# Layer-0 attention as one straight program over four pairs of batches, with transposed gates and circulant sums

## The diff under test

The loop becomes one straight program in which the eight batches, two at a time, are merged by stage numbers. A later pair's stages are numbered so that they begin before the earlier pair's last stages. `h` gets a second buffer, the normalised tokens get a copy `XN`, and waits count on from the semaphore values of earlier turns.

The gates are computed with features on partitions: 16 transposes fill four banks, the product with `mix_w` is 512 columns wide, the bias enters in the sigmoid, and the mixed values come out in the layout that the product with `out_w` takes, without transposes back. The circulant sums move from behind the convolution to behind the gate product, 512 columns wide. GpSimd takes over the copies that finish `SB`, the copy of half of `XN`, and the addition of `out_b`. The first loads are `h`, and the weights are awaited in two groups.

```diff
+def merge_turns(batch, when, turns):
+    running = {(turn, k): batch(k, turn) for turn in range(turns) for k in range(STREAMS)}
+    due = {(turn, k): (when(k, turn, next(running[turn, k])), turn, k) for turn, k in running}
+    while due:
+        turn, k = min(due, key=due.get)
...
-        circ = s.sb("circ", [P, NT, P])
+        circ = s.sb("circ", [P, 2 * NT - 1, P])
...
-        H = two("h1t", [P, NT, C])
+        H = [two(f"h1t{i}", [P, NT, C]) for i in range(2)]
+        XN = two("xn1", [P, NT, C])
...
+        UNIT = TURN + 2 * NT + 2
+        GATES = UNIT + NH2 + 2
+        PERIOD = GATES + 8 - CONV
+        def when(k, turn, stage):
+            return PERIOD * turn + stage
...
-                    yield 0
-                    sp.dma_start(H[k][:, :, :], rows(d["h0"], b)).then_inc(w.h_in, 16)
+                    if turn:
+                        yield UNIT + 5 - PERIOD
+                        sp.dma_start(H[turn % 2][k][:, :, :], rows(d["h0"], b)).then_inc(w.h_in, 16)
...
-                        sp.wait_ge(w.h_out, 48)
-            s.clear([x for w in sig for x in w.all])
...
     # VectorE: the first normalisation of the next pair
+                    yield UNIT + 18 - PERIOD
+                    dve.wait_ge(w.h_in, past.h_in + 16)
+                    norm_stats(dve, order, h, st, mv, w.mv_ready, NT)
+                    yield GATES + 1.7 - PERIOD
...
     # GpSimd
+                    nc.gpsimd.tensor_tensor(h[:, :, :], h[:, :, :], outb[:, None, :].to_broadcast([P, NT, C]), ALU.add)
...
+                        yield TURN + 2 * j - 0.2
+                        pool.wait_ge(w.sa_ready, past.sa_ready + j + 1)
+                        nc.gpsimd.tensor_copy(sb[:, :, 1:5:3, :], sa[:, :, 3, None, :].to_broadcast([P, NH, 2, HD]))
+                        nc.gpsimd.tensor_copy(sb[:, :, 2, :], sa[:, :, 5, :]).then_inc(w.sb_ready, 1)
...
     # TensorE, behind the convolution
-                            for j in (2 * half, 2 * half + 1):
-                                for t in range(NT):
-                                    last = nc.tensor.matmul(psO[:, C * (j % 2):C * (j % 2) + C], circ[:, (t - j) % NT, :], xp[:, t, :, 0:HD], ...)
...
     # TensorE, gates
+                    for c in range(2):
+                        yield GATES + 2 + c / 4
+                        for q in range(4):
+                            last = nc.tensor.matmul(psA[:, c, :], mixw[:, q, P * c:P * c + P], catT[:, q, :], start=(q == 0), stop=(q == 3))
+                    for c in range(2):
+                        yield GATES + 3 + c
+                        for t in range(NT):
+                            last = nc.tensor.matmul((psO, psX)[c][:, :], xn[:, t, P * c:P * c + P],
+                                                    circ[:, (-t) % NT:(-t) % NT + NT, :].rearrange("p j n -> p (j n)"), ...)
+                    yield GATES + 7
+                    pe.wait_ge(w.m_ready, past.m_ready + 2)
+                    for c in range(2):
+                        for j in (2 * c, 2 * c + 1):
+                            for i in range(2):
+                                last = nc.tensor.matmul(psA[:, c, C * (j % 2):C * (j % 2) + C], MIXT[k][:, i, P * j:P * j + P], outw[:, i, :], ...)
```

The convolution of a later turn waits until the `h` additions of the turn before have read `psA`:

```diff
+                    if turn:
+                        pe.wait_ge(w.h_ready, past.h_ready - 1)
```

More of the change, by code:

```diff
@@ L161, in _ @@
                 sp.wait_ge(blanked, 64)
+def merge_turns(batch, when, turns):
[3 more added lines that the diff above has]
+        turn, k = min(due, key=due.get)
+        try:
+            due[turn, k] = (when(k, turn, next(running[turn, k])), turn, k)
+        except StopIteration:
+            del due[turn, k]
 def layer0_attention(nc, d):
@@ L221, in layer0_attention @@
         GL = two("gl", [P, NT, C])
[L222 to L230, removed]
+        CXT = [x[:, 0:2, :] for x in LO]
+        CATT = [e[:, :, :].rearrange("p q (c n) -> p (q c) n", n=T) for e in EX]
+        GATE = [x[:, :, :].rearrange("p (c j) n -> p c (j n)", c=2) for x in LE]
+        MIXT = [x[:, :, :].rearrange("p (c j) n -> p c (j n)", c=2) for x in GL]
         SC = [e[0:2 * GR, 1, 512:512 + T] for e in EX]
@@ L234, in layer0_attention @@
         PSX = [s.ps(f"psX1_{k}", [P, 512]) for k in range(STREAMS)]
[L236 to L242, removed]
+        units = [("window", w) for w in range(NWIN)] + [("global", j) for j in range(NT)]
@@ L262, in _ @@
             def _(sp):
[L263 to L270, removed]
@@ new lines, in _ @@
+                for o, i in [(outb[:, :], d["out_b"].partition_broadcast(P)), (wgt[:, :], d["wgt"]),
+                             (mixw[:, :, :], d["mix_w"].rearrange("(c p) n -> p c n", p=P)),
+                             (outw[:, :, :], d["out_w"].rearrange("(c p) n -> p c n", p=P)),
+                             (rt[:, :, :], d["rt"].rearrange("(c p) r -> p c r", p=P))] + [
+                                 (circ[:, i, :], d["circ"][:, (-i) % NT, :]) for i in range(2 * NT - 1)]:
+                    sp.dma_start(o, i).then_inc(rest_in, 16)
@@ L288, in _ @@
                     nc.vector.memset(gT[KS:KS + 3, :, :], 1.0)
[L290 to L301, removed]
@@ new lines, in _, with batch, turned @@
+                merge_turns(batch, when, TURNS)
+            @block.scalar
+            def _(act):
+                def batch(k, turn):
+                    w, past = sig[k], Past(turn)
+                    psA, psO, psX, xT, catT, xp = PSA[k], PSO[k], PSX[k], XT[k], CATT[k], XP[k]
+                    yield GATES + 0.6 - PERIOD
+                    act.wait_ge(w.mv_ready, past.mv_ready + 1)
+                    if turn >= 2:
+                        act.wait_ge(w.x1_ready, past.x1_ready - NT)
+                    nc.scalar.activation(SD[k][:, :], MV[k][:, :, 1], ACT.Sqrt, bias=eps[:, 0:1]).then_inc(w.sd_ready, 1)
+                    yield CONV - 1.5
+                    act.wait_ge(w.xn_ready, past.xn_ready + 2)
+                    if turn:
+                        act.wait_ge(w.bct_psum, past.bct_psum)
+                    nc.scalar.copy(XN[k][:, 0:2, :].rearrange("p t (h d) -> p t h d", d=HD), xp[:, 0:2, :, 0:HD]).then_inc(w.xc_ready, 1)
+                    yield CONV + 1
+                    act.wait_ge(w.ct_psum, past.ct_psum + 1)
+                    nc.scalar.copy(CXT[k], psA[:, 0, :].rearrange("p (c t) -> p c t", c=2)).then_inc(w.ct_ready, 1)
+                    def turned(f, dst):
+                        act.wait_ge(w.ta_psum, past.ta_psum + f + 1)
+                        nc.scalar.copy(dst, psX[0:KS, :].bitcast(BF16).rearrange("p (h t) -> p h t", t=P)).then_inc(w.ta_ready, 1)
+                    yield GTURN + 0.8
+                    act.wait_ge(w.gt_ready, past.gt_ready + 1)
+                    if turn:
+                        act.wait_ge(w.ov_turned, past.ov_turned)
+                    nc.scalar.copy(GA[k][:, :, 0:3, :], GP[k][:, :, None, 0:HD].to_broadcast([P, NH, 3, HD])).then_inc(w.ga_hi, 1)
+                    for half in range(2):
+                        yield GTURN + half / 2 + 1.7
+                        turned(half, GT[k][0:KS, 8 * half:8 * half + 8, :])
+                    for j in range(NT):
+                        yield TURN + 2 * j - 0.5
+                        x = xp[:, j, :, 0:HD]
+                        act.wait_ge(w.ta_psum, past.ta_psum + 2 * j + 2)
+                        nc.scalar.copy(SA[k][:, :, 0:3, :], x[:, :, None, :].to_broadcast([P, NH, 3, HD])).then_inc(w.hi_ready, 1)
+                        for half in range(2):
+                            yield TURN + 2 * j + half + 0.5
+                            turned(2 * j + half + 2, AT[k][:, 8 * half:8 * half + 8, P * j:P * j + P])
+                    if turn:
+                        act.wait_ge(w.m_ready, past.m_ready)
+                    for i in range(NH2):
+                        yield UNIT + i
+                        act.wait_ge(w.s_done, past.s_done + i + 1)
+                        if i >= 2:
+                            act.wait_ge(w.pv_done, past.pv_done + i - 1)
+                        elif turn and i == 1:
+                            act.wait_ge(w.sc_out, past.sc_out)
+                        nc.scalar.activation(EX[k][:, i % 2, :], psA[:, :, :].rearrange("p q n -> p (q n)"), ACT.Exp,
+                                             scale=HD ** -0.5).then_inc(w.exp_done, 1)
+                        if i == 1:
+                            yield UNIT + 1.5
+                            act.wait_ge(w.ng_psum, past.ng_psum + 1)
+                            nc.scalar.copy(NGT[k][:, :], psX[:, 0:T // 2].bitcast(BF16)).then_inc(w.ng_ready, 1)
+                    yield GATES - 0.8
+                    act.wait_ge(w.pv_done, past.pv_done + NH2 - 1)
+                    act.wait_ge(w.cat_psum, past.cat_psum + 1)
+                    nc.scalar.copy(catT[:, 0, :], psA[:, 0, :]).then_inc(w.cata_ready, 1)
+                    yield GATES + 0.5
+                    act.wait_ge(w.pv_done, past.pv_done + NH2)
```

(203 more changed lines are left out.)

690 lines of the change are left out of this document (238 added, 452 removed).

## The program it belongs to

```python
local  = sliding_window_attention(xn)            # windows of 128, stride 64, 16 heads of 16
glob   = compressed_global_attention(xn, memory, conv_w, conv_b)   # 64 convolved + 64 learned tokens
bcast  = information_broadcast(xn)               # roll-and-add: a circulant matrix over the tokens
gate   = sigmoid(concat([local, glob], -1) @ mix_w + mix_b)
mixed  = gate * local + (1.0 - gate) * glob + bcast
h      = h + mixed @ out_w + out_b               # xn = layernorm(h); x1 = layernorm(h) follows
```

## Baseline

| what | value |
|---|---|
| median of three runs | 3958.7 us (3956.8 to 3961.78) |
| the profiled execution's own time | 3960.39 us |
| its span in the profile | 3958.7 us |
| TensorE matmul busy | 3334.8 us, 84% |
| VectorE busy | 1788.1 us, 45% |
| ScalarE busy | 1665.2 us, 42% |
| GpSimd busy | 359.8 us, 9% |
| mean granted TensorE clock | 0.926 of full speed |

### Its profile

One profiled execution on the slowest core, in us unless ns is written; L12 is line 12 of the kernel. 1 busy time (PEld: TensorE's weight loads), 2 busy tenths in 40 slices (PEclk: granted clock), 3 DMA queues, 4 the chain that ended last, 5 costly groups with the idle time before them and its releaser, 6 DMA issues. The chain is left out here.

```text
span 3958.7 us, 60135 instructions
## 1 busy us (share of the span) xinstructions
PE 3334.8 (84%) x22539; PEld 2210.2 (56%) x22539; DVE 1788.1 (45%) x5223; ACT 1665.2 (42%) x3914; POOL 359.8 (9%) x368
## 2 busy tenths in 40 slices
PE   2868768686999999998999999998799995997990
PEld 1646556573666666665565555565455453665660
DVE  3656556555666667763445444444234342000002
ACT  0534445353766676554455444454143331221210
POOL 3000000001112211210000000000001011000006
PEclk9888979798999999999999999999899997998995
DMA  6010000103222112113000000000101000212206
GB/s 222 9 44 2 31 21 20 31 11 105 50 54 52 50 50 53 48 40 117 27 4 25 27 27 25 20 9 21 61 27 33 11 17 16 101 55 78 88 11 180
DMA packets 150111, 185.26 MB, mean 47 GB/s; under 512 B 26993, under 2 KB 122524, under 8 KB 148800
## 3 DMA queue, kind: packets, MB, share of 16 engines
q1 hardware_dynamic: 142144, 166.48, 13.8%
q0 software_dynamic: 7680, 14.75, 1.4%
HBM read 92.27 MB, written 54.69 MB: 37 GB/s over the span
## 5 line engine op out<-in xcount | busy, mean ns | idle before, releaser
L1240 ACT ACTIVATE E<-sm,nm 128x256 f32<-128x256 f32 (+1 forms) x512 | 240.2, 472 | 246.7 <-DVE nm L1178 246.4
L1325 PE MATMUL psR<-zT,wqk 128*128 128x512 f32 x512 | 248.7, 610 | 1.1 <-ACTq L1221 1.1
L2640 DVE TENSOR_TENSOR eo<-psO,b 128x256 f32<-128x256 f32 x64 | 27.2, 425 | 492.3 <-PE psO L2610 492.3
L2629 ACT ACTIVATE hT<-psA,b 128x512 f32<-128x512 f32 x128 | 88.0, 687 | 332.5 <-PE psA L2599 332.5
L2599 PE MATMUL psA<-xT,w 128*128 128x512 f32 x512 | 226.6, 601 | 1.3 <-ACT xT L2621 1.3
L2610 PE MATMUL psO<-w,hT 128*128 128x256 f32 x1024 | 225.3, 381 | 1.6 <-ACT hT L2629 1.6
L2610 PEld LDWEIGHTS psO<-w,hT 128*128 128x128 f32 x1024 | 193.2, 190 | 30.9 <-ACT hT L2629 3.2
L549 ACT ACTIVATE E<-psA 128x1024 f32<-128x1024 f32 x176 | 179.9, 1024 | 62.0 <-PE psA L679 35.3
L2176 POOL DMA_INDIRECT disp_dram<-x,put x64 | 63.4, 991 | 1538.0 <-DVE put L2296 1520.9
L1178 DVE CUSTOM_DVE_ANT_0 sm<-psS,mask 128x256 f32<-128x256 f32 (+1 forms) x512 | 169.6, 387 | 65.3 <-PE psS L1342 42.7
L1534 PE MATMUL psR<-uT,wkv 128*128 128x384 f32 x512 | 194.6, 505 | 2.7 <-ACT wkv L1694 2.7
(11 more groups left out here) (382 smaller groups left out, 6885.1 us busy)
## 6 DMA issues: line engine op xcount, KB each, us to landing
qk<-rot SPq DMA_DIRECT2D x512, 64.0 KB, 2.0
w<-ew_dram SPq DMA_DIRECT2D x16, 1024.0 KB, 8.9
h<-h_dram SPq DMA_DIRECT2D x24, 512.0 KB, 5.3
disp_dram<-blank SPq DMA_DIRECT2D x4, 2048.0 KB, 15.7
x<-x_dram SPq DMA_DIRECT2D x16, 512.0 KB, 4.3
xd<-disp_dram SPq DMA_DIRECT2D x8, 1024.0 KB, 5.4
eo_dram<-eo SPq DMA_DIRECT2D x8, 1024.0 KB, 6.6
h_dram<-h_emb SPq DMA_DIRECT2D x8, 512.0 KB, 5.8
```

Of the source, the lines that this page charges most:

```text
L1240: last = nc.scalar.activation(E[:, k, q, 2 * P - w:], sm[:, k, q, 2 * P - w:], ACT.Exp, bias=nm[:, k, q:q + 1], scale=-1.0, accum_out=rs[: ...
L1325: last = nc.tensor.matmul(ps, w, zT[:, b % 2, c, :], start=(c == 0), stop=(c == 1))
```

## Expected

TensorE was taken to bound this part, busy 163.8 of 215.1 us in the second pass. Seams 66, gates 28 and start 10, less 14 us of losses, gave 90 us saved: 3869 us, within 3835 to 3908 us.

## Measured

Change in run time: -4.1%.

The changed kernel takes 3795.6 us (median of 4 runs, 3794.8 to 3800.7) against 3957.8 us for the kernel before in the same comparison: a ratio of 0.9593, 95% interval 0.9576 to 0.9609, or 162 us less. The forecast was 3869 us within 3835 to 3908: the direction was right, the size was far too small.

The account below looks back on a forecast made before the run.

Parts of the forecast that it names:

- The seams between two pairs: Between loop passes: 22 us saved at each of three seams, 66 us, by overlapping the next pair's load, normalisation and convolution.
- The gates: In each of four pairs' gates: 5 us of idle time and 2 us of transposes saved, 28 us in all.
- only moved: Circulant sums in the gates: they cost as many columns as before and fill the wait for sigmoid and mix.
- the convolution's latency is no longer filled: Behind the convolution, without the circulant sums: a loss, booked with GpSimd's copies at 3.5 us a pair, about 14 us.
- GpSimd's copies: Between the split and second transposes, where TensorE is busy: with the convolution's latency, 3.5 us lost a pair, about 14 us.
- The start: At the start all weights are awaited before `h` is loaded; loading `h` first saves about 10 us, once.
- The clock: At a pass's start TensorE's clock of 0.50 to 0.68 should rise too; nothing counted for it.
- The strongest way to a slower kernel: GpSimd's copies and in-order waits stall the split, 32 us a pair: net 24 us lost, 3983 us; slower by over 0.2%: 0.04.

## Review

### Why the direction was right and the gain was nearly twice the forecast

The main cause of the outcome is that TensorE, which bounds this part, no longer stands idle between and inside the pairs: its idle time in the part fell from 219 to 101 us, and its work became 41 us shorter, partly by 320 instructions fewer of 7360 and partly by a higher granted clock (0.87 to 0.93). The measured 159 us in the part divide as follows.

- **The seams between two pairs**, the largest share. Forecast: 22 us at each of three, 66 us, because the load, the normalisation and the idle share of a pair's tail (its second normalisation and the router's scores) disappear. Measured: with the stages put back one behind the other, in the changed kernel, it took 50 us more in all (45.5 in the part). The end of the loop's pass (stores awaited, barrier, load of `h`) is worth about 28 us more; that comes from comparing two kernels without overlap, with and without the loop, in which 29.3 and 19.9 us lie between a pair's last product and the next pair's first transpose, and was not run by itself. Together about 73.5 us. The mechanism was right. The forecast left the tail's 8 us of TensorE work in the sum; it went into a wait of the next pair's head, from its first transposes to those of `SB` (22.6 us with it, 23.3 without).
- **The gates.** Forecast: 7 us a pair, 28 us (5 us of idle time and 2 us of transposes), with the circulant sums "only moved", and in a further term a loss because the convolution's latency is no longer filled. This term was mis-sized, and it is the main step that failed: in the kernel before with the gates alone changed the part took 48.6 us less, 12.2 a pair, with that loss already taken off (14 us of sums left the head, the stretch from the convolution to the second transposes, and it became 9 us shorter). The gates themselves took the 14 us in and did not get longer: in the second pair of the changed kernel TensorE's idle time there fell from 9.7 to 1.3 us and its other work by 6.5 us, 4.0 of them transposes back. The forecast named the mechanism, sums that fill the wait of the sigmoid and the mix, but took only 5 us off for it. With 10.5 us of these products left out of the changed kernel, the gates became just 2.2 us shorter. TensorE then stood idle for 6.7 us; an estimated 3.6 of them come from GpSimd's addition of `out_b`, which the change placed beside the mix and which lengthened three VectorE steps from 0.69 to 2.57, 1.09 and 1.99 us. Moved work that lands in a wait counts with its full length, not as "only moved".
- **GpSimd's copies.** Forecast: with the convolution's latency, 14 us lost, since TensorE is busy for 108.7 of 127.0 us there. This step failed. With the copies back on VectorE the kernel took 3797.2 us against 3795.6, no difference. TensorE does wait for GpSimd, 11.4 us in four pairs, but it waits 11.6 us less for VectorE ahead of the other transposes. The forecast booked the new wait and not the old one: its row of 127 us had mixed two stages. In the split, up to the first scores, VectorE was busy for 41.8 of 44.9 us and TensorE for 31.6; in the units behind it (scores, exponentials, values) TensorE was busy for 64.1 of 66.0 us and VectorE for 34.8.
- **The negated limits.** The change also moved the step that turns the softmax limits from ahead of the first scores to behind them. It was not in the forecast at all, a term put at nothing without a reason. With the step put back the kernel took 18 us more (15 in the part), and TensorE's wait of 2.7 us for the limits came back.
- **The start.** Forecast: 10 us for loading `h` ahead of the weights. The first load of the part to the first convolution transpose took 23.8 us before and 12.8 after: 11 us, as forecast.
- **The clock.** The forecast saw 0.50 to 0.68 at a pass's start and counted nothing. With the gap there filled by useless products, the kernel before took 11 us less, 3943.2 against 3954.4 us.

Added up, 73.5 + 48.6 + 15 + 11 are 148 of the 159 us; the clock is in these terms and not beside them. The other 11 us were not traced to a cause. Some 7 of them lie in the split: from the kernel with the gates alone changed to the changed one without overlap it became 21.7 us shorter in four pairs, and the limits account for 14.4. Some 3 of the 162 us lie outside the part.

The strongest way to a slower kernel, a split stalled by the in-order waits and GpSimd, did not come about: the split is 5 us shorter a pair.

### What to carry to other kernels

When work moves off a stretch, ask what wait it lands in before booking it as neutral: here 14 us of products vanished into the gates and 8 us of tail work into the next head. When work moves to another engine, take off the wait that it relieves as well as booking the one that it makes. Cut stretches where the busiest engine changes, since one row over two stages hid that VectorE paced the first. And judge an edit by its own stretch of the trace as well as by the total, because code far behind it may shift by 40 us.

### What the runs showed of the hardware

**A later loop's time depended on an edit far ahead of it.** In two of the six experiments (the gates alone changed; three quarters of the circulant products left out) the unchanged stages behind took 3079 and 3073 us, and in all the other kernels 3032 to 3037 us. TensorE was held 12 times in place of 6 at one product in the hardware loop, up to 9.0 us each time and for 77 to 78 us in place of 51 to 52. In all eight kernels each of these waits ended 1.0 to 1.6 us after a packet of 16,384 bytes had landed on the DMA queue for instructions; the six added ones took 3.3 to 5.0 us. The Trainium skill, "Runtime: NRT & Kernel Launch", section "Instruction fetch mechanics", says that each engine's instruction memory is a small queue refilled in blocks. The trace agrees: the packets of this queue have one size, and TensorE starts again when one has landed. Why these two programs waited for two packets where the others waited for one was not tested; no run moved the loop's code and changed nothing else.

**GpSimd and VectorE got in each other's way, depending on where the operands lie.** A VectorE step of 128x512 with two operands in SBUF took 0.69 us alone and 2.57 us beside a 128x1024 GpSimd addition; a step with one of its operands in PSUM, started inside the next such addition (2.78 us), kept its 0.69 us. The Trainium skill, "SBUF — State Buffer", section "SBUF: two separate sides", says that a VectorE operation with two SBUF inputs and a GpSimd operation share a pair of ports that one holds for its whole instruction. The trace agrees.

**Work added in a gap made what followed faster.** After an idle seam the granted clock was 0.68 in the first 12 us of work, a mean of its two levels of 1.2 and 2.4 GHz; with six added products in the gap it was 1.00 over the whole head of the second pair. The convolution's products took 7.2 us there in place of 9.6, and the head 28.7 us in place of 32.5 as a mean of three pairs.
